# Attention and a mixture of experts in one kernel: experts in eight steps each, earlier gathers, keys ahead of queries

**Trace summary.** One profiled execution on the slowest core, in us unless ns is written; L12 is line 12 of the kernel. 1 busy time (PEld: TensorE's weight loads), 2 busy tenths in 40 slices (PEclk: granted clock), 3 DMA queues, 4 the chain that ended last, 5 costly groups with the idle time before them and its releaser, 6 DMA issues.

```text
span 530.8 us, 15491 instructions; the slowest of 8 cores (523.3 to 530.8 us)
## 1 busy us (share of the span) xinstructions
PE 434.6 (82%) x5670; PEld 342.0 (64%) x5670; DVE 335.2 (63%) x1032; ACT 287.0 (54%) x712; POOL 275.2 (52%) x420
## 2 busy tenths in 40 slices
PE   0497985668878999969799999989999999987745
PEld 0256852245557777758588787767878878765624
DVE  5858338786564666856636667757566676766343
ACT  1050215245473566746645577656765777876722
POOL 9312024658834456663536366554654655588611
PEclk9996769567798999999979999989999999999958
DMA  7028973456565355677674555787935344557952
GB/s 199 4 82 269 226 201 114 152 194 224 150 190 178 94 149 149 190 210 244 191 227 133 143 163 136 205 251 200 283 87 149 98 129 126 158 148 83 68 95 80
DMA packets 78966, 84.55 MB, mean 159 GB/s; under 512 B 7272, under 2 KB 63046, under 8 KB 78892
## 3 DMA queue, kind: packets, MB, share of 16 engines
q1 hardware_dynamic: 77356, 80.41, 51.9%
q0 software_dynamic: 1536, 3.15, 5.6%
HBM read 51.22 MB, written 33.36 MB: 159 GB/s over the span
## 4 chain that ended last, share of the span: by engine, by line
PE 50%; DVE 17%; issue 9%; POOL 8%; DMA 8%; ACT 3%; SPq 3%; DVEq 1%; POOLq 0%; another core or an unknown queue 0%; ACTq 0%
PE po L667 10%; PE aux L704 6%; PE aux L712 6%; PE pk L584 5%; PE tpy L640 4%; PE tpx L626 3%; PE lg L613 3%; POOL unfolded L1043 3%; DMA band<-eout,row_from 3%; PE lg L618 2%; DVE least L1406 2%; DVE lg L1410 2%; DVE qlin L1146 2%; DMA opnd<-lo 2%; DMA consts<-in_consts 2%
## 5 line engine op out<-in xcount | busy, mean ns | idle before, releaser
L1043 POOL TENSOR_TENSOR unfolded<-band,consts 128x256 f32<-128x256 f32 x128 | 91.8, 733 | 52.2 <-DVE band L1327 28.9
L1375 DVE TENSOR_REDUCE least<-lg 128x1 f32<-128x512 f32 x128 | 87.9, 687 | 41.7 <-PE lg L613 38.7
L988 ACT ACTIVATE probT<-tpx 128x512 f32<-128x512 f32 x128 | 77.4, 605 | 53.4 <-PE tpx L626 47.9
L1406 DVE TENSOR_REDUCE least<-lg 128x1 f32<-128x256 f32 (+1 forms) x128 | 54.6, 426 | 76.5 <-PE lg L618 74.5
L667 PE MATMUL po<-probT,vals 128*18 128x128 f32 (+1 forms) x2048 | 77.9, 283 | 1.0 <-POOL nearA L1100 0.5
L1000 ACT ACTIVATE prob<-lg,nmax 128x256 f32<-128x256 f32 x128 | 60.8, 475 | 31.2 <-DVE nmax L1414 24.4
L640 PE MATMUL tpy<-consts,prob 128*128 128x128 f32 x256 | 55.4, 299 | 10.1 <-issue 6.6
L667 PEld LDWEIGHTS po<-probT,vals 128*18 128x18 f32 (+1 forms) x2048 | 49.3, 99 | 15.6 <-issue 8.7
L626 PE MATMUL tpx<-qa,ka 105*128 105x128 bf16 x512 | 52.5, 228 | 5.7 <-DVE acc L1367 3.1
L1004 ACT ACTIVATE probT<-tpy 128x256 f32<-128x256 f32 x128 | 48.9, 382 | 9.3 <-PE tpy L626 7.1
L613 PE MATMUL lg<-ka,qa 105*128 105x512 bf16 x128 | 50.5, 395 | 2.2 <-DMA qa<-sums_d 1.5
(11 more groups left out here) (204 smaller groups left out, 887.4 us busy)
## 6 DMA issues: line engine op xcount, KB each, us to landing
prow<-prob SPq DMA_DIRECT2D x96, 128.0 KB
near<-prow SPq DMA_DIRECT2D x64, 128.0 KB
wi<-in_wi SPq DMA_DIRECT2D x16, 512.0 KB, 6.2
xn<-in_wo SPq DMA_DIRECT2D x16, 512.0 KB, 5.4
skew<-qlin SPq DMA_DIRECT2D x14, 512.0 KB, 4.0
band<-skew SPq DMA_DIRECT2D x12, 576.0 KB, 6.5
prow<-prob SPq DMA_DIRECT2D x32, 96.0 KB
skewed_first<-skew SPq DMA_DIRECT2D x4, 576.0 KB, 7.8
```

What stands on the lines that cost most here:

```text
L988: a.activation(places(NT // 2, NT), tpx[:], ACT.Exp, scale=-1.0).then_inc(tpx_read, 1)
L1043: p.tensor_tensor(unfolded[:, n % NU], band[:, hd % NB, t:t + 2].rearrange("p s c -> p (s c)"), fmask[:], ALU.mult).then_inc(unfolded_read ...
L1375: v.tensor_reduce(found[:, 0:1], bank(far_bank(n)), AX.X, ALU.min).then_inc(far_least, 1)
L1406: v.tensor_reduce(found[:, 1:2], yb[:, end:], AX.X, ALU.min)
```

**Timings so far.**

| | us |
|---|---|
| three timed runs | 530.81 (530.16 to 531.87) |
| profiled execution | 532.64 |
| its span, slowest core | 530.8 (cores 523.3 to 530.8) |
| TensorE busy | 434.6 (82%) |
| VectorE busy | 335.2 (63%) |
| ScalarE busy | 287.0 (54%) |
| GpSimd busy | 275.2 (52%) |

**Reference program.**

```python
def attention(x, Wq, Wk, Wv, Eq, Ek, Ev):            # 16 heads of 16, 1024 tokens
    rel = clip(r[:, None] - r[None, :], -64, 64) + 64
    a_q, a_k, a_v = Eq[rel], Ek[rel], Ev[rel]
    logits = (q @ k.T + rel_k(q, a_k) + rel_q(k, a_q) + pos_pos(a_q, a_k)) * scale
    attn = softmax(logits)
    return attn @ v + einsum('bhlm,lmd->bhld', attn, a_v)

def experts(x, w_router, wi, wo):                    # 8 experts, top 2, capacity 128, F = 1024
    dispatch, combine = routing(x, w_router)
    expert_in = einsum('gth,gtec->gech', x, dispatch)
    h = gelu(einsum('gech,ehf->gecf', expert_in, wi))
    expert_out = einsum('gecf,efh->gech', h, wo)
    return einsum('gech,gtec->gth', expert_out, combine)

xn = layernorm(x)
out = x + attention(xn, ...) + experts(xn, ...)
```

**Change tried.** Four things. (1) An expert takes eight steps instead of ten: the second product is one slice of 256 columns instead of two of 128. Its weights come in runs of four whole rows for each partition, two loads for an expert, and the columns of wi are read with a stride of four elements to match. The weights are asked for five and six steps ahead. (2) The gathers stand in steps 91 to 106 instead of 111 to 126; VectorE adds two gathered tiles a step from step 111 on, instead of four a step from 129, and folds in the attention at step 124 instead of 133. (3) Keys are projected, split, stored and loaded ahead of queries, and the second copy of the first group's keys is made by GpSimd from the first instead of by six loads. (4) Only heads 0 and 1 get their query rows ahead of step 0, and only head 0 and 1 their skew trips; the rows of heads 2 and 3 are made in steps 0 and 1. Two value tiles instead of four are made ahead of step 0. The routing steps come one step later.

```diff
-QL_FIRST, QL_CHUNKS = 3, -(-ST // 3)
-QL_PER_STEP, QL_FROM, RQ_FROM = 2, 1, 21
+QL_FIRST, PAIR_CHUNKS = 3, -(-2 * NT // 3)
+QL_CHUNKS = 2 * PAIR_CHUNKS
+QL_PER_STEP, QL_FROM, RQ_FROM = 2, 2, 22
-ROUTE_AT, RANKS_AT, ROWS_AT, SCATTER_AT = 1, 5, 6, 7
+ROUTE_AT, RANKS_AT, ROWS_AT, SCATTER_AT = 1, 6, 7, 8
-V_BEFORE = 4
-CLEAR_AT = 8
+V_BEFORE = 2
+CLEAR_AT = 9
+ADD_AT = (3, 8, 10)
+WI_AHEAD, WO_AHEAD = 5, 6
-MOE_KINDS = (("up", 0, 0), ("down", -1, 0), ("up", 0, 1), ("down", -1, 1), ("xin", 1, 0))
-MOE_END = MOE_FROM + 2 * (len(MOE_KINDS) * E + 4)
+MOE_KINDS = (("up", 0, 0), ("down", -1, 0), ("up", 0, 1), ("xin", 1, 0))
+MOE_END = MOE_FROM + 2 * (len(MOE_KINDS) * E + 2)
 GATHER = MOE_END + 4
-SUMS = 4
-SUM = GATHER + TOPK * NT + 2
-FOLD = SUM + TOPK * NT // SUMS
+SUMS = 2
+SUM = GATHER + TOPK * NT + 4
+FOLD = max(SUM + TOPK * NT // SUMS, (2 * (H - LATE) - 1) * QD + LOUT + 1)
...
-        units = [(wq, OP_Q, 0), (wk, OP_K, 0), (wq, OP_Q, 1), (wk, OP_K, 1)]
+        units = [(wk, OP_K, 0), (wq, OP_Q, 0), (wk, OP_K, 1), (wq, OP_Q, 1)]
...
                 def moe_loads(n):
-                    ahead = moe_slice(n + 3)
+                    ahead = moe_slice(n + WI_AHEAD)
                     if ahead and ahead[0] == "up":
...
+                    for half in range(UP):
+                        ahead = moe_slice(n + WO_AHEAD - half)
+                        if ahead and ahead[0] == "down":
+                            e = ahead[1]
+                            ge(sp, down_done, e)
+                            sp.dma_start(wo[:, half], i["wo"][e].rearrange("(c m i) d -> m c i d", c=UP, m=P)[:, half]).then_inc(wo_in[half], 16)
...
-                for part in range(PARTS):
-                    load_first(OP_K, part, 0, k_second)
...
-                skew_load(0, 2)
-                skew_load(0, 3)
...
+                skew_store(0, 1)
+                skew_load(0, 1)
...
                 for n in range(END + 1):
                     store_rest(n)
+                    if n in (1, 2):
+                        skew_store(0, n + 1)
+                    if n == 3:
+                        skew_load(0, 2)
+                        skew_load(0, 3)
                     step(n)
...
-                                last = t_.matmul(aux[:, f * CAP:(f + 1) * CAP], wi[:, k % 2, h, f * P:(f + 1) * P], xinT[:, e % 2, h],
+                                last = t_.matmul(aux[:, f * CAP:(f + 1) * CAP], wi[:, k % 2, h].rearrange("p (m i) -> p i m", m=P)[:, f], xinT[:, e % 2, h],
...
                         for f in range(FT):
-                            last = t_.matmul(aux[:, 0:P], hid[:, e % 2, f, :], wo[:, k % 2, f, :], start=f == 0, stop=f == FT - 1)
+                            last = t_.matmul(aux[:, 0:D], hid[:, e % 2, f, :], xn[:, f, :], start=f == 0, stop=f == FT - 1)
...
+                def first_rows(n):
+
+                    for c in range(PAIR_CHUNKS + 3 * n, PAIR_CHUNKS + 3 * n + 3):
+                        pe.wait_ge(ql_ready, c)
+                        ql_first(c, pk)
...
                     if n < NT - V_BEFORE:
                         pe.wait_ge(v_read, V_BEFORE + n)
                         value_of(V_BEFORE + n, po)
+                    if n < 2:
+                        first_rows(n)
...
+                pool.wait_ge(k_first, 16 * SLOTS)
+                for j in range(GH):
+                    mine = ka[0:KR, 0, j].bitcast(F32)
+                    p.tensor_copy(mine[:, 0:S // 2], mine[:, S // 2:S]).then_inc(k_copied, 1)
...
+                        if n == GATHER + NT:
+                            pool.wait_ge(unfolded_ready, NT * NB * (H // NB))
...
-                for c in range(QL_CHUNKS):
-                    first_read(c, first_bank(c))
-                    if c == PARTS_AT:
-                        parts_first(False)
-                    if c == LOW_PART_AT:
-                        parts_first(True)
-                    if c == SUMS_AT:
-                        split_sums(0, bank(0)[:, 0:SQ])
...
+                parts_first(False)
+                split(tk[:], marks[:, 0:3], tabk[:], kparts).then_inc(tabs_ready, 1)
+                parts_first(True)
+                for c in range(PAIR_CHUNKS):
+                    first_read(c, first_bank(c))
+                split_sums(0, bank(0)[:, 0:SQ])
...
-                    if n in (1, 3, 4):
-                        add_first((1, 3, 4).index(n) + 1)
+                    if n < 2:
+                        for c in range(PAIR_CHUNKS + 3 * n, PAIR_CHUNKS + 3 * n + 3):
+                            first_read(c, pk)
+                    if n in ADD_AT:
+                        add_first(ADD_AT.index(n) + 1)
...
-                    if SUM <= n < FOLD:
+                    if SUM <= n < SUM + TOPK * NT // SUMS:
```

More of the change, by code:

```diff
@@ L77 @@
 END = STEPS + LOUT - 2
-QL_FIRST, QL_CHUNKS = 3, -(-ST // 3)
-QL_PER_STEP, QL_FROM, RQ_FROM = 2, 1, 21
+QL_FIRST, PAIR_CHUNKS = 3, -(-2 * NT // 3)
+QL_CHUNKS = 2 * PAIR_CHUNKS
+QL_PER_STEP, QL_FROM, RQ_FROM = 2, 2, 22
 QL_STEPS = -(-ST // QL_PER_STEP)
 LOAD_LAG = 2
-ROUTE_AT, RANKS_AT, ROWS_AT, SCATTER_AT = 1, 5, 6, 7
-PARTS_AT, LOW_PART_AT, SUMS_AT = 2, 4, 5
-V_BEFORE = 4
-CLEAR_AT = 8
+ROUTE_AT, RANKS_AT, ROWS_AT, SCATTER_AT = 1, 6, 7, 8
+PARTS_AT = 2
+V_BEFORE = 2
+CLEAR_AT = 9
+ADD_AT = (3, 8, 10)
 RQ_W = 16
@@ L195, in build @@
         unfolded = sb("unfolded", [P, NU, WIN])
+        skewed_first = sb("skewed_first", [P, 2, SL * P])
         qlin = sb("qlin", [P, 2, NT, P])
@@ L239, in build @@
         tabq_first = eb("tabq_first", [GH * HD, GH, NXT])
-        zero, skewed_first, warm = eb("zero", [P, NT, P]), eb("skewed_first", [P, GH, SL * P]), eb("warm", [P, 8])
+        zero, warm = eb("zero", [P, NT, P]), eb("warm", [P, 8])
         early.close()
@@ L246, in build @@
         wi = sb("wi", [P, 2, DH, UW])
-        wo = xn[:].rearrange("p (c t) d -> p c (t d)", c=2).rearrange("p c (f d) -> p c f d", d=P)
+        wo = xn[:].rearrange("p (c i) d -> p c i d", c=UP)
         hid = sb("hid", [P, 2, FT, CAP])
@@ L274, in build @@
         cols_ready, unit_done = sem("cols_ready"), sem("unit_done")
-        q_first, k_first, k_second = sem("q_first"), sem("k_first"), sem("k_second")
+        q_first, k_first, k_second, k_copied = sem("q_first"), sem("k_first"), sem("k_second"), sem("k_copied")
         proj_ready, sums_done, sums_read, sums_ready, sums_out, pickers_ready = (
@@ L301, in build @@
         gathered, sum_ready, y_ready, y_out = sem("gathered"), sem("sum_ready"), sem("y_ready"), sem("y_out")
-        units = [(wq, OP_Q, 0), (wk, OP_K, 0), (wq, OP_Q, 1), (wk, OP_K, 1)]
+        units = [(wk, OP_K, 0), (wq, OP_Q, 0), (wk, OP_K, 1), (wq, OP_Q, 1)]
         unit_banks = [(tpx[:], tpy[:]), (bank(1), bank(2)), (tpx[:], tpy[:]), (tpx[:], tpy[:])]
         w_loads = [(w[:], i[n].rearrange("(h p) d -> p h d", p=P), done)
-                   for n, w, done in (("wq", wq, wq_in), ("wk", wk, wk_in), ("wv", wv, wv_in), ("wr", wr, wv_in))]
+                   for n, w, done in (("wk", wk, wk_in), ("wq", wq, wq_in), ("wv", wv, wv_in), ("wr", wr, wv_in))]
         def window(t):
@@ L319, in first_tiles @@
         def first_tiles(c):
-            return range(QL_FIRST * c, min(ST, QL_FIRST * (c + 1)))
+            pair, at = divmod(c, PAIR_CHUNKS)
+            return range(2 * NT * pair + QL_FIRST * at, 2 * NT * pair + min(2 * NT, QL_FIRST * (at + 1)))
         def ql_count(g, n):
@@ L389, in skew_store @@
                 def skew_store(g, j):
-                    sp.wait_ge(ql_ready, ql_count(g, skew_step(j) - 1) if g else -(-NT * (j + 1) // QL_FIRST))
+                    sp.wait_ge(ql_ready, ql_count(g, skew_step(j) - 1) if g else PAIR_CHUNKS * (j // 2) - (-NT * (j % 2 + 1) // QL_FIRST))
                     sp.dma_start(skew[j, 0:P * NT * P].rearrange("(p c) -> p c", p=P), ql_place(g, j).rearrange("p t c -> p (t c)")).then_inc(skew_out[j], 16)
@@ L400, in skew_load @@
                     src = bass.AP(skew.tensor, j * (P * NT * P + P), [[NT * P - 1, P], [1, SL * P]])
-                    dst = band[:, hd % NB].rearrange("p s c -> p (s c)") if g else skewed_first[:, j]
+                    dst = band[:, hd % NB].rearrange("p s c -> p (s c)") if g else skewed_first[:, j % 2]
+                    if not g:
+                        ge(sp, head_ready, j - 1)
                     sp.dma_start(dst, src).then_inc(skew_in[j], 16)
@@ L438, in moe_loads @@
                             :, :, UW * ahead[2]:UW * (ahead[2] + 1)]).then_inc(wi_in[k % 2], 16)
+                    ahead = moe_slice(n + 3)
                     if ahead and ahead[0] == "xin":
@@ L444, in moe_loads @@
                         sp.dma_start(xin[:], ein[e * CAP:(e + 1) * CAP]).then_inc(xin_in, 16)
[L445 to L450, removed]
+                    for half in range(UP):
[4 more added lines that the diff above has]
+                            sp.dma_start(wo[:, half], i["wo"][e].rearrange("(c m i) d -> m c i d", c=UP, m=P)[:, half]).then_inc(wo_in[half], 16)
```

(92 more changed lines are left out.)

**Predicted.** TensorE was taken to bound the kernel between steps 8 and 111, with the change acting mostly at the two ends. Sum: 530.8 - 14 - 1 - 4 = 511.8 us; predicted 512 us, between 502 and 523.

**Outcome.** Slower: a run takes 6.9% more time than it did.

The changed kernel takes 566.5 us (median of 4 runs, 565.1 to 572.2) against 531.3 us of the kernel before, a ratio of 1.0685 (95% interval 1.061 to 1.076). It is 35 us slower where 19 us faster was forecast. Times here are medians over all executions, while the ratios leave out two executions in a slower state (one of the kernel with late gathers, one of the kernel before), so a ratio can differ a little from the quotient of two medians. The profiled execution has a span of 564.6 us on its slowest core (554.2 to 564.6 us), TensorE is busy for 471.4 us (434.6 us before), GpSimd for 277.9 us, VectorE for 336.7 us.

What follows compares the result with a forecast made beforehand.

Steps and rivals of the forecast that it cites:

- the front: Ahead of step 0: one key load and fewer skew trips bring it 10 us earlier, 6 us given back, -4 us.
- the early gathers: At the end: gathers twenty steps ahead take the 13.35 us wait off the chain, costing about the same earlier, -14 us.
- the middle: Expert steps 19 to 87: matmuls closer, streamed columns unchanged, no term; -1 us for fewer weight loads and idle time.
- the strongest way to lose: Steps 19 to 87: strided weight reads or closer slices hold TensorE longer, about 534 us; chance of slower 0.05.

Runs made afterwards that it cites:

- the kernel with late gathers: Changed kernel with wi's columns read plain and the gathers back in steps 111 to 126; 547.8 us, 1.0279 of the kernel before.
- the front alone: Kernel before with only parts 3 and 4 of the change (keys first, less work ahead of step 0); 548.2 us against 533.9 us.

**Why the prediction was wrong.**

The main cause of the measured outcome is the strided read of the first expert product's weights: put into the kernel before by itself, it took the kernel from 533.9 to 554.0 us, 20 of the 35 us. The load of wi went from 192 to 329 ns (256 of them, so at most 256 x 0.137 = 35 us) and TensorE, which bounds the steps with experts (busy for 20 to 24 of each 25 us from 175 to 450 us on the slowest core of the kernel before), can't hide it. Undone in the changed kernel it gave back 12 us in the median and 15 us on the mean core, less than alone. With plain columns that kernel loses time elsewhere: from 275 to 300 us TensorE is busy for only 16 to 23 of 25 us on its cores, at a granted clock of 0.77 to 0.88 (between its two levels, 0.5 and 1.0), where with strided columns it was busy for 23 to 24 us at 1.00, and on the slowest core it waits 6.5 us there for one load of an expert's rows. Whether that is the whole difference is not shown. The second cause is the front, 14 us by itself, and the third the early gathers, 7 us.

What the prediction added up, term by term:

- *Streamed columns stay the same, so the middle gets no term but -1 us.* This is the step that failed with the largest loss. Only the moving columns were counted; the same diff turned the stationary operand's columns into a strided read. That was named as the strongest way to lose, but it stood at nothing in the sum, and even there the kernel was to end at about 534 us, with a chance of 0.05 for any slower time. The rest of the term was about right: the eight steps with plain columns, alone, made the kernel 0.6% faster (530.5 us against 533.9 us). The Trainium skill, "SBUF — State Buffer", section "Door 1: The DMA port swizzle", describes lines of 16 bytes that need at least two accesses each for full bandwidth. A stride of four float32 elements takes one element from each such line, and the trace agrees that this is slow: 329 ns against 192 ns. The same section of the Trainium skill gives 4 fp32 as how far one can stride for free; at that very stride the loads here took 1.7 times as long (329 / 192), and the measurement decides.

- *Step 0 comes 10 us earlier, and the first steps give back 6 us, in sum -4 us.* Both sizes were off, and the sign of the sum. The front alone made the kernel before 14 us slower (548.2 us against 533.9 us). Step 0 came 3 us earlier, not 10, because the DMA waits of 8.90 and 6.89 us had run beside TensorE's logits, value tiles and key chunks, which then stood in the chain themselves. In the kernel before TensorE was idle for only 1.47 us ahead of step 0 and busy for 23.53 of the 25 us from 50 to 75 us; in the changed kernel it was busy for 25.00 of them, at a granted clock of 0.56. The fifth step was already 5 us later and the 20th 11 us later: the query rows of heads 2 and 3 pass through one PSUM bank in steps 0 and 1, some 1.9 us for each of six rounds (0.95 us of TensorE and 0.89 us of VectorE that can't overlap), with value tiles and the rest of the second projections between the same steps. The granted clock was lower too: from 125 to 150 and from 150 to 175 us it was 0.83 and 0.82 in the mean of the cores with the front alone, and 0.90 and 0.91 in the kernel before (its two levels are 0.5 and 1.0). Which of its two parts, keys first or less ahead of step 0, loses how much of the 14 us, and how much is the clock, was not tried and stays open.

- *Early gathers take a wait of 13.35 us off the end, and cost about the same where they stand then, -14 us.* The wait did go: from the 125th step to the end the kernel with plain columns took 29 us with early gathers and 42 us with late ones. But from the 90th step to the 125th it took 102 us against 86 us, and in the time of the slowest core the early gathers were 7 us slower (554.8 us against 547.8 us). The step read the old cost of the gathers as GpSimd's issue time alone. They also fill the DMA engines, and each step's probabilities make a trip over the same engines; with late gathers these trips wait as long (the longest 11.1 us, against 11.6 us with early ones), but none of the waits is in the chain, which has the wait for the last gather instead (16.4 us); with early ones two of them stand in the chain of running steps, 10.00 and 12.05 us. The reason that they fill the engines is that nearly all second choices are dropped (984 to 1008 of 1024 on a core) and read one row: with these reads spread over other rows, which gives sums of no use but the same amount of data, the same kernel fell from 554.8 to 543.2 us, and the gather queue's share of the DMA engines from 48.8% to 8.3% of a stretch of 45 us. The kernel before pays this already: its last eight gathers held the engines for 70.6% of 32 us, its first eight for 19.6% of 20 us. Whether spread rows would shorten its wait of 13.35 us was not tried. The adds, two tiles a step, came to stand in the reductions' way on VectorE, 22.49 us busy of 25 from 500 to 525 us; what that costs was not measured by itself.

The parts, each measured in its own setting, add up to 20 (stride) + 14 (front) + 7 (early gathers) - 3 (eight steps) = 38 us against 35 us measured. That they come so close is partly luck. In the changed kernel the stride gave back 12 us and not 20, and the front and the eight steps together, with plain columns and late gathers, cost 16 us (547.8 us against 531.5 us), where apart they add up to 11.

**What to carry to other kernels.**

When a diff reorders data to give a DMA long runs, look at who reads the other side of the permutation: here the runs of the weights got longer and the weight load, on the bounding engine, took 1.7 times as long. A wait that is taken away at the front uncovers the work that it hid, so price the next engine in line before the saved wait is booked. And moving a transfer off the end is worth only what it doesn't take from transfers in the middle: ask how long it holds the DMA engines, not how long its issue takes.

**What was not expected of the hardware.**

Gathers of 128 rows of 1 KB each from DRAM, in which nearly all indices name the same row, held the DMA engines for 48.8% of 45 us at 1.05 MB, and for 8.3% at 0.93 MB when the indices named different rows. And a float32 weight load of 128 columns took 329 ns with a stride of four elements, at a granted clock of 1.00, against 192 ns without, with the same matmul behind it.
